# Block 1's inverse root of the keys' norms as one power on GpSimd in a decoder layer on eight cores

## What was changed

For block 1 the first step of `key_root` (the sums brought from PSUM to SBUF, with a floor) stays on VectorE. The other eight are replaced by one tensor-tensor power of GpSimd over 128x32, with the exponent -0.5 read from a 128x1 tile; it stands in GpSimd's order between the decay of block 1 and the layer norm root of block 0. The eight steps leave a constant factor of -16/3 in the root, the power doesn't, so the product's scale differs by block. Block 0 is as before.

```diff
--- before.py
+++ after.py
@@ -218,6 +218,7 @@
         early_loaded = [plain(f"early_loaded{n}") for n in range(8)]
         filled = plain("filled")
         y_stored = plain("y_stored")
+        key_power = plain("key_power")
 
 
         ln1_stat, ln1_rstd = ([signal(f"ln1_{m}{t}", 2) for t in range(TT)] for m in ("stat", "rstd"))
@@ -294,6 +295,13 @@
         def h_columns(i, c):
 
             return (bank_c, bank_d)[c][i][:, c * TOK:(c + 1) * TOK]
+
+        def root_scale(i):
+
+            return ROOT_SCALE if i == 0 else 1.0
+
+        def key_scale(i):
+            return root_scale(i) / 4.0
 
         def hidden(i, k):
             return (ff_u[k % UPS] if k < FTS or apart(i, k) else ff_w[k % 2])[i]
@@ -414,6 +422,12 @@
             def norm3_rstd(i, t):
                 rstd(i, t, ln3_stat, ln3_rstd, ln3, SX)
 
+            def key_root(i):
+
+                pool.wait_ge(*k_norm.at(i, 1))
+                flat_v, flat_t = (r[i][:, :, :].rearrange("p t h -> p (t h)") for r in (v_k, t_k))
+                pool.tensor_tensor(flat_t, flat_v, power[:, :].broadcast_to([P, TT * HEADS]), ALU.pow).then_inc(key_power, 1)
+
             def decay(i):
 
                 pool.wait_ge(*gam_tanh.at(i, KC))
@@ -468,6 +482,7 @@
             decay(0)
             open_gate(0)
             decay(1)
+            key_root(1)
             norm2_rstd(0, 0)
             norm2_rstd(0, 1)
             open_gate(1)
@@ -611,7 +626,10 @@
                                ACT.Copy).then_inc(done.sem, 1)
 
             def widen_keys(i):
-                act.wait_ge(*k_norm.at(i, 1 + ROOT))
+                if i == BLOCKS - 1:
+                    act.wait_ge(key_power, 1)
+                else:
+                    act.wait_ge(*k_norm.at(i, 1 + ROOT))
                 widen(i, t_k, k_wide)
 
             def widen_mem(i):
@@ -1546,7 +1564,7 @@
 
                 dve.wait_ge(*gated_kv.at(i, 1))
                 dve.wait_ge(*rk_ps.at(i, 1))
-                dve.scalar_tensor_tensor(kvt[i][:, c, :], kvt[i][:, c, :], KEY_SCALE, bank_a[i][:, c * TOK:(c + 1) * TOK], ALU.mult,
+                dve.scalar_tensor_tensor(kvt[i][:, c, :], kvt[i][:, c, :], key_scale(i), bank_a[i][:, c * TOK:(c + 1) * TOK], ALU.mult,
                                          ALU.mult).then_inc(b_ready.sem, 1)
 
             def scan(i, c):
@@ -1876,19 +1894,11 @@
             out_root(0, 6)
             out_root(0, 7)
             out_root(0, 8)
-            key_root(1, 1)
-            key_root(1, 2)
-            key_root(1, 3)
-            key_root(1, 4)
-            key_root(1, 5)
             gate_keys_values(1)
             scale_out(0)
-            key_root(1, 6)
             gate_out(0, 0)
             gate_out(0, 1)
             weight_low(4)
-            key_root(1, 7)
-            key_root(1, 8)
             keys_low(1)
             mixer_residual(0, 0)
             norm2_stats(0, 0)
```

## What the kernel has to compute

```python
def _l2norm(t):
    n = jnp.sqrt(jnp.sum(t * t, axis=-1, keepdims=True))
    return t / jnp.maximum(n, 1e-12)

x_conv = _causal_depthwise_conv(x, conv_w, conv_b)
q = _l2norm((x @ Wq.T).reshape(Bq, Tq, N_HEADS, HEAD_DIM))
k = _l2norm((x @ Wk.T).reshape(Bq, Tq, N_HEADS, HEAD_DIM))
v = (x @ Wv.T).reshape(Bq, Tq, N_HEADS, HEAD_DIM)
input_gate = jax.nn.sigmoid(x_conv @ Wig.T + b_ig)
gamma = jax.nn.sigmoid(x_conv @ Wg.T + b_g)
bterm = input_gate * k * v
...
_, mem = jax.lax.associative_scan(scan_op, (aterm, bterm), axis=1)
mem_n = _group_norm(mem, mn_w, mn_b, N_HEADS, EPS_GN)
out = _group_norm(mem_n * q, gn_w, gn_b, N_HEADS, EPS_GN)
out = out * output_gate @ Wo.T
```

## Baseline

| | before |
|---|---|
| runs | 146.25, 146.52 and 158.53 us |
| median | 146.52 us |
| profiled execution: its own time | 146.63 us |
| its span, slowest core (all cores) | 144.8 us (143.7 to 144.8) |
| TensorE matmul busy | 128.0 us (88%) |
| VectorE busy | 114.6 us (79%), 308 instructions |
| ScalarE busy | 80.2 us (55%) |
| GpSimd busy | 45.0 us (31%), 82 instructions |
| granted TensorE clock, by core | 0.996 to 1.0 |

### One profiled run, no edit

One profiled execution on the slowest core, in us unless ns is written; L12 is line 12 of the kernel. 1 busy time (PEld: TensorE's weight loads), 2 busy tenths in 40 slices (PEclk: granted clock), 3 DMA queues, 4 the chain that ended last, 5 costly groups with the idle time before them and its releaser, 6 DMA issues. The chain is left out here.

```text
span 144.8 us, 2959 instructions; the slowest of 8 cores (143.7 to 144.8 us)
## 1 busy us (share of the span) xinstructions
PE 128.0 (88%) x962; PEld 99.0 (68%) x962; DVE 114.6 (79%) x308; ACT 80.2 (55%) x183; POOL 45.0 (31%) x82
## 2 busy tenths in 40 slices
PE   0289999979798999987999999995999999999990
PEld 0167998858584655574887666763778888988880
DVE  0447698988899989899999998998965788437882
ACT  3149796569692958753246949763315324444420
POOL 6405001000024000042053100389985237686000
PEclk9999999999999999999999999999999999999998
DMA  5899999910000000000000000000000000001102
GB/s 130 180 268 323 327 348 318 319 41 0 0 0 0 0 5 0 0 0 7 0 0 0 0 5 0 0 7 0 2 0 5 2 0 0 5 0 36 40 1 72
DMA packets 3678, 8.83 MB, mean 61 GB/s; under 512 B 560, under 2 KB 2224, under 8 KB 3664
## 3 DMA queue, kind: packets, MB, share of 16 engines
q1 hardware_dynamic: 3376, 8.41, 19.0%
q10 hardware_dynamic: 288, 0.23, 0.5%
HBM read 8.12 MB, written 0.52 MB: 60 GB/s over the span
## 5 line engine op out<-in xcount | busy, mean ns | idle before, releaser
L447 POOL TENSOR_TENSOR work<-work 128x256 f16<-128x256 f32 x23 | 17.1, 753 | 18.2 <-ACT work L720 17.6
L1243 PE MATMUL bank_c<-wfd_h,work 128*128 128x256 f16 x84 | 17.6, 273 | 1.9 <-POOL work L447 1.9
L720 ACT ACTIVATE work<-work 128x256 f16<-128x256 f32 x27 | 11.1, 415 | 12.5 <-POOL work L440 6.2
L440 POOL TENSOR_TENSOR work<-work 128x256 f32<-128x256 f32 x17 | 13.8, 823 | 12.6 <-ACT work L704 11.1
L713 ACT ACTIVATE work<-bank_a 128x256 f32<-128x256 f32 x14 | 5.4, 382 | 11.8 <-PE bank_a L905 11.7
L1243 PEld LDWEIGHTS bank_c<-wfd_h,work 128*128 128x128 f16 x84 | 7.4, 97 | 5.3 <-POOL work L447 3.0
L428 POOL TENSOR_SCALAR work<-work 128x512 f32<-128x512 f32 x2 | 1.5, 750 | 30.5 <-ACT work L592 30.5
L1749 DVE SCALAR_TENSOR_TENSOR work<-work,bank_a 128x256 f32<-128x256 f32 x14 | 5.9, 419 | 6.3 <-ACT work L713 6.1
L905 PE MATMUL bank_a<-work,wfu_h 128*128 128x256 f16 x56 | 10.7, 272 | 0.0
L905 PE MATMUL bank_a<-work,wfg_h 128*128 128x256 f16 x56 | 10.7, 272 | 0.0
L905 PE MATMUL bank_b<-work,wfg_h 128*128 128x256 f16 x48 | 9.2, 272 | 0.0
(11 more groups left out here) (231 smaller groups left out, 376.1 us busy)
## 6 DMA issues: line engine op xcount, KB each, us to landing
stage<-in_wfg SPq DMA_DIRECT2D x2, 896.0 KB, 13.7
stage<-in_wfu SPq DMA_DIRECT2D x2, 896.0 KB, 15.5
stage<-in_wfd SPq DMA_DIRECT2D x2, 896.0 KB, 14.6
wqkv<-in_wqkv SPq DMA_DIRECT2D x2, 256.0 KB, 5.7
out_y<-x SPq DMA_DIRECT2D x4, 128.0 KB, 2.0
x_in<-in_x SPq DMA_DIRECT2D x3, 128.0 KB, 6.0
wgate<-in_wgate SPq DMA_DIRECT2D x1, 272.0 KB, 6.9
wqkv<-in_wqkv SPq DMA_DIRECT2D x2, 128.0 KB, 4.5
```

The costliest lines, as they stand in the source:

```text
L440: pool.tensor_tensor(ff_w[k % 2][i], src, wx[i], ALU.mult).then_inc(weighted.sem, 1)
L447: pool.tensor_tensor(hid_l[k % 2][i], hidden(i, k), hid_h[k % 2][i], ALU.subtract).then_inc(hid_low.sem, 1)
L720: act.activation(hid_h[k % 2][i], hidden(i, k), ACT.Copy).then_inc(hid_high.sem, 1)
L1243: ins = pe.matmul(down_columns(i, t), h[k % 2][i][:, tile(t)], w[:, k, :], start=first and (t == 0 or i == BLOCKS - 1), stop=last, skip_gr ...
```

## Expected

VectorE was taken not to bind ahead of 43 us, the wait for GpSimd's power to delay its product: 1.7 - 0.55 = 1.15 us, some 0.2 lost later, so 146.5 + 1.0 = 147.5 us, range 146.4 to 150.5.

## Timing with the edit

The edit cost 5.7% of the run time.

| | before | after |
|---|---|---|
| runs | 146.25 to 146.52 us | 154.24 to 155.07 us |
| ratio, 95% interval | | 1.0573 (1.0521 to 1.0626) |
| span of core 1 in the profile | 144.8 us | 151.0 us |
| VectorE busy, instructions (core 1) | 114.6 us, 308 | 113.4 us, 300 |
| GpSimd busy, instructions (core 1) | 45.0 us, 82 | 50.3 us, 83 |

The changed kernel is about 8.4 us slower (146.4 x 0.0573), or 5.7%.

The account below looks back on a forecast made before the run.

Parts of the forecast that it names:

- taking eight steps off VectorE gains nothing: VectorE ahead of block 1's scan: the eight steps, about 1.5 us, count for no gain, as VectorE waits for TensorE's output projection.
- The start of the power and what waits for it: GpSimd behind block 1's decay: power starts at 43.5 us; product late by its length less 0.55, norm 2's root less 0.65.
- The power's length: GpSimd's power for block 1's keys: 1.2 to 2.2 us, likeliest 1.7, if 32 columns overlap as in a multiply and add.
- the prediction's own sum: Whole kernel: delay 1.7 - 0.55 = 1.15 us, some 0.2 lost in later waits, so 146.5 + 1.0 = 147.5 us.
- The case of columns that hardly overlap: Rival on GpSimd's power: 0.1 to 0.35 us a column, 3.7 to 11 us in all, time 149.5 to 157; slower-by-over-2% chance 0.18.
- slower by over 2%: Outcome class for the whole kernel's time, given 0.18, beside 0.80 for within 2% and 0.02 for faster by over 2%.
- Most of the delay reaches the end: From block 1's product to the kernel's end: VectorE runs with hardly a gap, so most of the 1.15 us delay should arrive.
- some 0.2 us of it lost in later waits: Behind block 1's product: of the 1.15 us delay, some 0.2 us is lost in later waits before the end.

## Review

### Why the prediction was wrong

The main cause of the slowdown from about 146.4 to 154.8 us is the length of GpSimd's power, 5.43 us for 128x32, at a place where two chains wait for it at once; its second part is TensorE's clock, which fell to half behind that wait. With the same power moved to where GpSimd was idle the kernel took 146.3 to 146.8 us, a ratio of 1.000 (0.997 to 1.003) to the kernel before. With the power left in its place and TensorE's idle time filled with matmuls for nobody, the clock didn't fall and the kernel took 150.7 to 151.7 us.

- **That taking eight steps off VectorE gains nothing: right.** The prediction said that VectorE wasn't the bound where the eight steps stood. It had indeed been waiting for TensorE's output projection. Its idle time ahead of the residual grew from 0.24 to 0.59 us, and with the power out of the way the product came at the same 4.43 us behind the start of the projection as before.
- **The start of the power and what waits for it: right.** It was put right behind the decay of block 1, with the widening, the spread and the layer norm root of block 0 behind it. The prediction gave the delay of VectorE's product, ahead of the scan of block 1, as the power's length less 0.55 us. For 5.43 us that is 4.88; with TensorE kept at full clock the product was 4.86 us late, and with the fallen clock 5.31, as the spread itself took 1.08 us instead of 0.60.
- **The power's length: wrong, and this step sank the forecast.** It was estimated at 1.2 to 2.2 us, likeliest 1.7, on the thought that 32 columns overlap in the power as they do in a multiply and add. They hardly do. One column took 0.55 us, 16 took 2.91 and 32 took 5.43: 0.157 us for each column beyond the first. The term was too small by 3.7 us. Put the measured 5.43 us into the prediction's own sum and it gives 151.2 us (146.5 + 4.88 - 0.2), which is what the kernel took with TensorE's clock kept up, and not what it took without. The case of columns that hardly overlap had been named, with 0.1 to 0.35 us each and 149.5 to 157 us, but "slower by over 2%" was given only 0.18; that those bounds hold the measured 154.8 us as well is owed to their width, as the clock wasn't in them. The trace of the kernel before couldn't tell the two cases apart: a single column shows the fixed part and one element's work in one sum.
- **TensorE's clock: left out, the second step that failed.** The sum had no term for it. TensorE stood idle for 4.66 us, and its granted clock was then 0.50 for some 10 us. With 20 idle matmuls in the gap the clock stayed at 1.00, and the kernel took 150.7 to 151.7 us in place of 154.2 to 155.1, still with the power where it was. On core 1 the maxima came 2.56 us earlier for it. The kernel before has a few idle matmuls just ahead of this place, and the new gap begins behind them.
- **Most of the delay reaches the end: right; some 0.2 us of it lost in later waits: not found.** The second transposition of the maxima was 7.43 us late on core 1 and VectorE's last instruction 7.41, so the later waits absorbed nothing. The prediction's reason, that VectorE has hardly a gap behind this place, wasn't tested.
- **The two chains aren't two costs.** With the eight steps kept and the power beside them for nobody, a single run took 154.10 us: VectorE waited 4.68 us for the one-column root behind the power. To have freed the keys' chain alone wouldn't have helped.

The sum as it should have stood: 4.9 us of delay at full clock and 2.6 of half clock make 7.4 to 7.5 us on core 1, and all of it reached VectorE's last instruction. The device time rose by 8.4 us (interval 7.6 to 9.2), as it goes by the slowest core. The rest isn't outside the spans: the time less the longest span was 1.8 to 1.9 us in runs of both kernels (146.63 less 144.8 before, 154.24 less 152.4 after). It is between the slowest core and core 1. A part of it is the clock, which cost 2.6 us on core 1 and up to 2.9 on another; what makes up the other part stays open.

### What to carry to other kernels

A chain of small steps of 0.19 us each is cheap: eight of them on VectorE took 1.5 us where one GpSimd instruction took 5.43. Price an operation by two sizes before moving it, as one row of one column says nothing of the slope. Ask of a long instruction not only who waits for its result but who stands behind it in its engine's order, and put it where the engine is idle and its input is long ready. And where a change opens a gap of some microseconds on TensorE, count the slow matmuls behind it as well; here they made up a third of the loss on core 1.

### What the runs showed of the hardware

- GpSimd's power on f32, with the exponent read from a second tile: 0.55 us for 128x1, 2.91 for 128x16, 5.43 for 128x32, this last the same to 2 ns on all eight cores. GpSimd's product of two f32 tiles took 0.82 us for 256 columns, 3.2 ns a column with everything; a column of the power took 157 ns. The Trainium skill, "GPSIMD Engine Reference", section "3.1 Elementwise — side-by-side cycle accounting", gives about 2.6 cycles an element for an addition of two tensors. At the 1.2 GHz that the section counts with, an estimate from it is 0.55 us for the 256 columns of the product, beside 0.82 measured with the fixed part, but 0.07 us for the 32 columns of the power, beside 5.43 measured: the rate of an addition doesn't price a power.
- Idle gaps of 2.15, 4.66 and 4.84 us on TensorE brought its granted clock to 0.50. How long it stayed there didn't follow the gap: 6.8 or 10.2 us, both of them behind each of the three gaps, on different cores. Behind the same gap of some 4.7 us, in one execution, it was 10.2 us on five cores and 6.8 on a sixth, and there the clock cost 0.7 us in place of 2.5 to 2.9. From the end of the gap on TensorE was busy nearly all of the time. Gaps of 0.92 and 1.29 us in the kernel before left the clock at 1.00.
- The 5.43 us of GpSimd's power beside VectorE's scan and the masking of keys left these at 1.27 and 1.20 us, as without it.
